# Five one-hot slot groups per pair of tensor comparisons in the adjacency build of a graph network, and a later first lookup

**Profile.** The page is one execution under the profiler, slowest core; times in us unless marked ns, Lnnn a source line. Parts: engine busy times, 40 slices in busy tenths (PEclk is TensorE's granted clock), DMA queues, the critical chain, the costliest instruction groups (busy, mean ns, idle before and its releaser), DMA issues.

```text
span 2727.5 us, 42004 instructions
## 1 busy us (share of the span) xinstructions
PE 2580.1 (95%) x16397; PEld 1478.7 (54%) x16397; DVE 1488.3 (55%) x5515; ACT 613.4 (22%) x737; POOL 156.5 (6%) x113
## 2 busy tenths in 40 slices
PE   2879999957999999999999999999999999999998
PEld 0657666733555555556555555555555555555555
DVE  6999999867777666666656623333222221112222
ACT  2768888760000011111111100000000000000000
POOL 3000000002000011111111100000000200000000
PEclk9999999988999999999999999999999999999999
DMA  6225222225767655555555555454554454545554
GB/s 162 77 71 75 93 94 94 105 76 169 221 207 221 186 175 174 173 172 171 172 180 169 148 150 185 138 139 136 139 138 136 136 136 138 138 137 155 151 151 115
DMA packets 233638, 395.59 MB, mean 145 GB/s; under 512 B 42298, under 2 KB 214158, under 8 KB 229976
## 3 DMA queue, kind: packets, MB, share of 16 engines
q1 hardware_dynamic: 203728, 326.08, 42.0%
q10 hardware_dynamic: 28904, 64.79, 7.3%
q0 software_dynamic: 800, 1.94, 0.2%
HBM read 343.43 MB, written 49.32 MB: 144 GB/s over the span
## 4 chain that ended last, share of the span: by engine, by line
PE 77%; DVE 18%; DMA 1%; ACT 1%; DVEq 1%; issue 1%; SPq 0%; ACTq 0%; POOL 0%; POOLq 0%
PE PS L1575 71%; DVE S L899 8%; DVE S L898 6%; PE PS L1760 1%; DMA XN<-in_x_dram 1%; PE PS L1767 1%; PE PS L1768 1%; PE PS L1782 1%; DMA HR<-adjacency 0%; PE PS L1765 0%; PE PS L1791 0%; PE PS L1764 0%; PE PS L1714 0%; PE PS L1740 0%; ACT XN L1391 0%
## 5 line engine op out<-in xcount | busy, mean ns | idle before, releaser
L1575 PE MATMUL PS<-HR,HN 128*128 128x500 fp8e3 (+1 forms) x5096 | 1061.3, 366 | 2.4 <-issue 1.9
L1575 PE MATMUL PS<-HR,AGN 128*128 128x500 fp8e3 (+1 forms) x4606 | 926.1, 350 | 3.2 <-DMA HR<-adjacency 3.1
L1575 PEld LDWEIGHTS PS<-HR,HN 128*128 128x128 f16 x5096 | 489.8, 97 | 517.2 <-issue 5.7
L1575 PEld LDWEIGHTS PS<-HR,AGN 128*128 128x128 f16 x4606 | 445.0, 97 | 391.1 <-issue 6.1
L1575 PE MATMUL PS<-S 128*128 128x245 f16 x1250 | 336.5, 276 | 43.1 <-DVE S L899 38.7
L899 DVE TENSOR_SCALAR S<-S,RBW 128x245 f16<-128x245 f16 x1250 | 341.5, 273 | 0.0
L1081 DVE TENSOR_SCALAR AT<-PS,SC 128x384 f32<-128x384 f32 (+24 forms) x100 | 43.2, 472 | 513.1 <-PE PS L1575 496.4
L898 DVE TENSOR_SCALAR S<-iot,RBW 128x128 f16<-128x128 f16 x1250 | 297.4, 238 | 2.3 <-PE PS L1575 1.7
L1575 PEld LDWEIGHTS PS<-S 128*128 128x128 f16 x1250 | 120.0, 97 | 166.7 <-issue 40.5
L1230 DVE TENSOR_SCALAR TB<-iot,dstF 128x208 f16<-128x208 f16 x833 | 159.1, 270 | 5.9
L677 POOL TENSOR_TENSOR AT<-AT,dstI 128x1088 f32<-128x1088 f32 x49 | 100.6, 2053 | 827.1 <-DVE mxe L1204 827.1
(11 more groups left out here) (241 smaller groups left out, 1821.6 us busy)
## 6 DMA issues: line engine op xcount, KB each, us to landing
HR<-adjacency SPq DMA_DIRECT2D x588, 437.5 KB, 3.5
AT<-source_lanes ACTq DMA_DIRECT2D x49, 544.0 KB, 5.2
AT<-in_edge_attr_dram ACTq DMA_DIRECT2D x48, 544.0 KB, 4.6
adjacency<-HN SPq DMA_DIRECT2D x9, 1531.2 KB, 5.5
adjacency<-HR SPq DMA_DIRECT2D x8, 1531.2 KB, 5.7
adjacency<-TB SPq DMA_DIRECT2D x8, 1531.2 KB, 5.6
HR<-adjacency SPq DMA_DIRECT2D x49, 218.8 KB, 2.5
edge_rows<-AT ACTq DMA_DIRECT2D x8, 416.0 KB, 12.6
```

The costliest lines, as they stand in the source:

```text
L1575: return t_.matmul(out_, w, m, start=start, stop=True, skip_group_check=True)
```

**Starting point.**

- time, median of 3: 2728.84 us (2728.23 to 2730.37)
- the profiled execution: 2729.3 us, span 2727.5 us
- TensorE matmul busy: 2580.1 us (95%) x16397
- VectorE busy: 1488.3 us (55%) x5515
- ScalarE busy: 613.4 us (22%) x737
- chain that ended last: PE 77%, DVE 18%, DMA 1%, ACT 1%
- of it L899 and L898 (one-hots): 8% and 6%

**Reference program.**

```python
edge_index = jnp.stack([src, dst])
x = _layernorm(x + _L0_gnn_ref(x, edge_index, ...))   # h = x + segment_sum(x[src], dst); two dense layers with relu
x = _layernorm(x + _L1_gnn_ref(x, edge_index, ...))   # four GCN convolutions, weights dinv[src] * dinv[dst]
x = _layernorm(x + _L2_gnn_ref(src, dst, x, edge_attr_64, ...))  # messages h[src] + e, edge norm by degree
x = _layernorm(x + _L3_gnn_ref(x, edge_index, ...))   # two SAGE convolutions, mean over neighbours
```

**Patch.**

- The one-hots of five slots are made by two comparisons of one tensor with another. The numbers to compare with are stored four times side by side, so that each operand has rows of four f16 neighbours; the second one-hot has 248 columns, of which 245 are used.
- Those fourfold copies lie in the second halves of two buffers, the one-hots in that of a third. The copies are made at the start by VectorE and ScalarE, one half each, and later by ScalarE: 2 of 1,024 elements in place of one of 512, four times.
- The ring is 3 groups of 5 slots instead of 8 slots. VectorE waits and signals once a group, TensorE waits once a group.
- The first degree lookup comes after piece 8 instead of piece 1; the 49 lookups are spread over the pieces from 8 to 86 instead of 1 to 86.

```diff
+    WB = 5
     SLOT = 376
-    RINGS = 8
+    RINGS = 3
+    REP = 4
+    HC4 = -(-NB * WD // REP) * REP
...
-        HOT = S5[:, :].bitcast(f16)
-        iotC = HOT[:, SLOT * RINGS:SLOT * RINGS + HC]
+        HOT0, VAL0 = 6144, 7168
+        HOT = TB[:, :].bitcast(f16)[:, HOT0:HOT0 + WB * RINGS * SLOT]
+        V4 = [t[:, :].bitcast(f16)[:, VAL0:VAL0 + REP * NWS].rearrange("p (t r) -> p t r", r=REP) for t in (HN, HR)]
+        iotC = S5[:, :].bitcast(f16)[:, 0:HC4]
...
-        LP = [1 + g * (PCS - 6) // (NG - 1) for g in range(NG)]
+        LP = [PIECES + 1 + g * (PCS - PIECES - 6) // (NG - 1) for g in range(NG)]
...
             dve.wait_ge(s_ltp, 1)
-            v.tensor_copy(LCT[:, :, 0:WA * P], PS[:, 0:2 * WA * P].rearrange("p (k c) -> p k c", k=2))
-            dve.drain().then_inc(s_ct, 1)
+            v.tensor_copy(V4[1][:, 0:WA * P, :], PS[:, 512:512 + WA * P].unsqueeze(2).to_broadcast([P, WA * P, REP]))
+            dve.drain()
+            dve.wait_ge(s_ct, 1)
...
+            def hots_of(t):
+                h = SLOT * (t % (WB * RINGS))
+                rows_ = HOT[:, h:h + WB * SLOT].rearrange("p (w c) -> p w c", c=SLOT)
+                for row, c0_, n in ((iot, 0, P), (iotC, P, HC4)):
+                    c4 = n // REP
+                    last = v.tensor_tensor(rows_[:, :, c0_:c0_ + n].rearrange("p w (c r) -> p w c r", r=REP),
+                                           row[:, 0:n].rearrange("p (c r) -> p c r", r=REP).unsqueeze(1).to_broadcast([P, WB, c4, REP]),
+                                           V4[c0_ > 0][:, t:t + WB, :].unsqueeze(2).to_broadcast([P, WB, c4, REP]), ALU.is_equal)
+                last.then_inc(s_oh, 1)
...
-                if t >= RINGS:
-                    dve.wait_ge(s_cm, t - RINGS + 1)
-                v.tensor_scalar(HOT[:, h:h + P], iot[:, 0:P], LOT[:, t:t + 1], None, ALU.is_equal)
-                v.tensor_scalar(HOT[:, h + P:h + P + HC], iotC, CT[:, t:t + 1], None, ALU.is_equal).then_inc(s_oh, 1)
+                if t % WB == 0:
+                    if (t + WB - 1) // (2 * P) > (t - 1) // (2 * P):
+                        dve.wait_ge(s_ct, (t + WB - 1) // (2 * P) + 1)
+                    if t >= WB * RINGS:
+                        dve.wait_ge(s_cm, t - WB * (RINGS - 1))
+                    hots_of(t)
...
-                            c.copy(LCT[:, :, g * P:(g + 2) * P], SPARE[s % 2].rearrange("p (k c) -> p k c", k=2)).then_inc(s_ct, 1)
+                            for e in range(2):
+                                last = c.copy(V4[e][:, g * P:(g + 2) * P, :],
+                                              SPARE[s % 2][:, 2 * P * e:2 * P * (e + 1)].unsqueeze(2).to_broadcast([P, 2 * P, REP]))
+                            last.then_inc(s_ct, 1)
...
-                    pe.wait_ge(s_oh, t + 1)
+                    if t % WB == 0:
+                        pe.wait_ge(s_oh, t // WB + 1)
```

More of the change, by code:

```diff
@@ L66, in build @@
     WA = 2
+    WB = 5
     SLOT = 376
-    RINGS = 8
+    RINGS = 3
+    REP = 4
+    HC4 = -(-NB * WD // REP) * REP
+    assert NW % WB == 0 and P + HC4 <= SLOT
     EV = [(4 * k, min(4 * k + 4, SUBW)) for k in range(-(-SUBW // 4))]
@@ L200, in build @@
         LF, CF, VF = (AT[:, k * NWS:(k + 1) * NWS] for k in range(1, 4))
-        LCT = RBW[:, 0:2 * NWS].rearrange("p (k c) -> p k c", k=2)
-        LOT, CT, D5, *PJ = (RBW[:, k * NWS:(k + 1) * NWS] for k in range(5))
+        D5, *PJ = (RBW[:, k * NWS:(k + 1) * NWS] for k in range(2, 5))
         GW = RBW[:, 3 * NWS:3 * NWS + WG * RUN].bitcast(i32)
@@ L240, in build @@
         A16 = [t[:, 0:(NB * SD_ + 3) // 4].bitcast(f8)[:, 0:NB * SD_] for t in (HN, HR, TB)]
-        HOT = S5[:, :].bitcast(f16)
-        iotC = HOT[:, SLOT * RINGS:SLOT * RINGS + HC]
+        HOT0, VAL0 = 6144, 7168
+        assert 2 * HOT0 >= NB * SD_ and HOT0 + WB * RINGS * SLOT <= 2 * NP
+        assert VAL0 >= RING * SD_ * QB and VAL0 + REP * NWS <= 2 * NP
+        HOT = TB[:, :].bitcast(f16)[:, HOT0:HOT0 + WB * RINGS * SLOT]
+        V4 = [t[:, :].bitcast(f16)[:, VAL0:VAL0 + REP * NWS].rearrange("p (t r) -> p t r", r=REP) for t in (HN, HR)]
+        iotC = S5[:, :].bitcast(f16)[:, 0:HC4]
         AE = [AT[:, o + k * EWD:o + (k + 1) * EWD] for k in range(2)]
@@ L523, in general @@
                 sp.wait_ge(s_agn, 16 * (p + 1 + (p >= 4)))
-            sp.wait_ge(s_oh, NW)
+            sp.wait_ge(s_oh, NW // WB)
             for k in range(3):
@@ L585, in _ @@
             g_.iota(iot[:, :], [[1, WIN]], base=0, channel_multiplier=0, allow_small_or_imprecise_dtypes=True)
-            g_.iota(iotC, [[1, HC]], base=1, channel_multiplier=0, allow_small_or_imprecise_dtypes=True)
+            g_.iota(iotC, [[1, HC4]], base=1, channel_multiplier=0, allow_small_or_imprecise_dtypes=True)
             g_.affine_select(out=I16[:, :], in_=O16[:, :], compare_op=ALU.is_equal, fill=0.0, base=0, pattern=[[1, P]], channel_multiplier=-1)
@@ L892, in _ @@
                     factors(s_sr, s_deg)
-                if t % (2 * P) == 0 and t:
-                    dve.wait_ge(s_ct, t // (2 * P) + 1)
-                h = SLOT * (t % RINGS)
-                if t >= RINGS:
-                    dve.wait_ge(s_cm, t - RINGS + 1)
-                v.tensor_scalar(HOT[:, h:h + P], iot[:, 0:P], LOT[:, t:t + 1], None, ALU.is_equal)
-                v.tensor_scalar(HOT[:, h + P:h + P + HC], iotC, CT[:, t:t + 1], None, ALU.is_equal).then_inc(s_oh, 1)
+                if t % WB == 0:
[4 more added lines that the diff above has]
+                    hots_of(t)
                 if t == 6 * SUBW:
@@ L1327, in _ @@
                 act.dma_start(flat_rows[o_:o_ + P * KJ].rearrange("(p j) -> p j", j=KJ), KP).then_inc(s_rows, 16)
+            act.wait_ge(s_ltp, 1)
+            c.copy(V4[0][:, 0:WA * P, :], PS[:, 0:WA * P].unsqueeze(2).to_broadcast([P, WA * P, REP])).then_inc(s_ct, 1)
             act.wait_ge(s_scale, 1)
@@ L1594, in _ @@
                 for g in range(WA):
-                    last = t_.transpose(PS[:, (k * WA + g) * P:(k * WA + g + 1) * P], t[:, g * P:(g + 1) * P], ident[:, :])
+                    last = t_.transpose(PS[:, 512 * k + g * P:512 * k + (g + 1) * P], t[:, g * P:(g + 1) * P], ident[:, :])
             last.then_inc(s_ltp, 1)
```

**After the run.** New time over old: 0.9728, so faster.

The changed kernel takes 2655.71 us (median of four, 2652.03 to 2656.02) against 2728.97 us for the kernel before (also a median of four): a ratio of 0.9728, 95% interval 0.9711 to 0.9745, 73.3 us less. The profiled execution spans 2654.3 us.

What follows compares the result with a forecast made beforehand. VectorE was taken to bound the build, with TensorE the limit afterwards in steady stretches. Gains of 32 us steady, 20 crowded and 17 lookup, less 4 given back, made 65 us: 2664 us, range 2645 to 2692.

Steps and rivals of the forecast that it cites:

- Who was the limit: Adjacency build: VectorE sets the pace at 354 ns a slot, TensorE could run 324, so at most 30 ns a slot.
- The rate of the new comparison: Build's one-hots: about 0.65 ns an element all in, between 0.30 and 1.27, some 245 ns a slot.
- 324: Not a run: TensorE's ns a slot from 126 to 140 us, living on slots in store, 105 ns a matmul.
- the way to a slower kernel that the prediction named: Build: tensor comparison stays at 1.1 to 1.27 ns an element, 1,250 slots lose 86 ns each, about 2820 us; slower: 0.07.
- The steady stretch: Steady slots of the build: some 1,050 gain 30 ns each, 32 us.
- The crowded start: Build stretches where VectorE does other work between slots: some 200 slots gain up to 110 ns each, 20 us.
- the 4 us to give back: Build: larger fourfold copies and a slower first group cost 4 us.
- The lookup: First lookup, moved later: 17 us won of TensorE's 23.7 us wait for its one-hot.

**Why the prediction was right.**

**The main cause.** The time fell because VectorE's one-hots no longer set TensorE's pace through the adjacency build. Comparing two f16 tensors whose innermost elements are neighbours costs 0.51 ns an element, 797 and 491 ns for the two comparisons of five slots, and VectorE then needs some 240 ns a slot (a group of five every 1.21 us) where its two scalar comparisons a slot needed 354; TensorE's own pace, 125 slots in 40 us, is 320. With the scalar comparisons put back, in the same deeper ring and with the same rare waits, the kernel took 2709.5 us instead of 2655.7: 53.8 us are the comparison's, give or take the 1.5 us by which the kernel before differed between the two series. The rest of the 73.3 us belongs to the later first lookup: with the lookups alone put back the kernel took 2674.5 us, 18.8 more.

**Who was the limit.** The prediction took VectorE for the limit of the build, from a window in which it was busy for all 40 us with 113 slots, although TensorE too was shown 99% busy there. Counting TensorE's matmuls, 115 ns each against 105 in a window where it had slots in store, gave 30 ns a slot to win. This held: 381 matmuls fit in 40 us after the change, where 348 did before, and VectorE waits 89 us for TensorE. The busy share alone would have said that nothing can be won.

**The rate of the new comparison.** No row before showed the new form, only bounds of 0.30 and 1.27 ns an element. The prediction took 245 ns a slot, a choice between them; it came to about 240. The exact rate mattered little: the two comparisons handle 1,880 elements for five slots, so TensorE stays the limit under 0.86 ns an element, all in (324 x 5 / 1,880), and the build gets slower only above 0.94 (354 x 5 / 1,880). On which side of these it fell did matter, and the fourfold storage decides that: with the value read at a step of 0, all else equal, one element more cost 1.04 ns, a group took 2.09 us (1.11 ns an element, 418 ns a slot) and the kernel 2788.7 us, slower than before. That was the way to a slower kernel that the prediction named, put at 440 ns a slot and about 2820 us.

**The steady stretch.** Foreseen were 1,050 slots at 30 ns, 32 us. Between slot 302 and the end of the build the traces show 30.8 us for 948 slots, 32.5 ns each.

**The crowded start.** This term was sized too low: 20 us for some 200 slots in which VectorE does other work, less 4 us given back for larger copies and a slower first group. With some 100 steady slots at 30 ns that makes 19 us up to slot 302; the traces show 24.1. These 5 us are the largest part of what the forecast of 65 us lacked; the rest is 2.4 us of the steady stretch and about 1 us after the last lookup. TensorE's matmul of slot 101 starts 10.5 us earlier than before (91.8 against 102.3 us), that of slot 201 11.2 us (128.6 against 139.8) and that of slot 301 23.7 us (166.1 against 189.8). So the first and the third hundred slots, the crowded ones, gain 11.9 and 12.5 us, about 120 ns a slot in place of 100, and the second hundred 0.7. Of the 4 us to give back the traces show 1.4, by which the first one-hot matmul starts later (48.0 against 46.6 us); what the larger copies cost was not measured by itself. One reading was wrong: the 170 instructions of VectorE from 140 to 180 us were taken for 85 slots, but some are its other work, and the stretch held 74. How many slots are crowded, and what each gains, stood in no row that was read, so it is partly luck that this term came as near as it did.

**The lookup.** Foreseen were 17 us of a 23.7 us wait, since the next pieces of the pass, 2 to 6, had all they need by 617 us, ten before the first lookup could start. Added alone to the kernel before it gave 16.6 us, and taken out of the changed kernel it cost 18.8. Not all of the wait comes back, because a wait of 6.2 us appears at the second lookup, where VectorE has many short instructions. The two parts of the change act at different times and add, 53.8 and 18.8 to 72.6 of 73.3 us.

**What to carry to other kernels.**

When two engines both look fully busy, count the instructions of one in a window where it works from store and in a steady window; the difference per item is about what a faster partner can give (30 ns by that count here, 32.5 measured). A comparison of tensors in place of many scalar ones paid here with f16 neighbours innermost in every operand; storing a value four times side by side bought that, and reading it with a step of 0 lost it, which was 133 us. And place the first use of a product behind work that is already fit to run: here the wait for the first lookup, 23.7 us, held back five pieces of work, the last of which had all it needs ten microseconds before the wait ended.

**What was not expected of the hardware.**

GpSimd's gathers by indirect DMA, eight of ten issued while the first slots are made, take much longer to issue in the kernel with the tensor comparisons. The gathers in the kernel before, then in the changed one (duration in ns, min/median/max):

```profile
L598 POOL DMA_INDIRECT AT<-edge_rows,rowA x10: 942/946/952, 33.5 to 60.9; - x10
```

```profile
L607 POOL DMA_INDIRECT AT<-edge_rows,rowA x10: 942/1872/5225, 33.6 to 67.5; - x10
```

With the comparisons at a step of 0 the median was 1386 ns and the longest 3920, and with scalar comparisons in the deeper ring 982 and 2330, against 946 and 952 in the kernel before. The last gather ends 10.9 us later than before (67.5 + 5.2 = 72.7 us, against 60.9 + 0.9 = 61.8), and VectorE waits for it, as the timeline after shows:

```profile
74.32 0.69 DVE L766 TENSOR_SCALAR AT<-AT 128x1024 int32<-128x1024 int32 x1 [2.45 <-DMA AT<-edge_rows,rowA]
```

So the median is far off only where two-input comparisons run. Whether these delay GpSimd, and by what, was not isolated. The Trainium skill, "SBUF — State Buffer", section "Who interferes with whom", says that a tensor_tensor with both inputs in SBUF contends with GpSimd's reads, and infers that the generation of descriptors is not stalled by it. If the comparisons are the cause, the first half fits these rows, as the gathers read their row numbers from SBUF, and the inference does not fit a gather, whose issue went from 946 to 1872 ns in the median. The cost here is small: VectorE waits 3.3 us in all for gathered rows, in two waits, against 0.7 before, because most of these rows are needed only at slot 60.
